# Layer 0's cross attention with its queries, keys and shifts held in SBUF instead of being rearranged through DRAM

## What was changed

Layer 0's cross attention no longer stores or loads anything. Four stages, each of one chunk and one half of the heads (eight heads), take the place of the split queries. In a stage the queries are a plain fp32 matmul, copied to SBUF with 8 heads of 16 on the 128 partitions. The keys are copied eight times, each copy masked to one head. The maxima come from fp32 matmuls over 64 partitions each (two row groups, 308 columns each), the scores from fp32 matmuls over 32 partitions each (four row groups, 512 columns each). The shift is transposed in bf16, copied to SBUF, and added to the scores by a bf16 matmul against a selecting matrix, also in row groups. The exponentials are taken two heads at a time over 1024 columns. A stage holds two units of four heads. Layer 1's context projections, which ran among the first units, now run behind the last one; the second halves of layer 1's context and MLP preparations move to other steps on GpSimd.

```diff
+        head = STK[:, 0].rearrange("p h n -> p (h n)")
+        headf = head.bitcast(F32)
+        QT = headf[:, 0:NQ * CH].rearrange("p (s n) -> p s n", s=NQ)
+        KM0 = headf[:, NQ * CH:NQ * CH + CT * HPM * L].rearrange("p (m h n) -> p m h n", m=CT, h=HPM)
+        SEL = head[:, 6656:6656 + 2 * L].rearrange("p (e n) -> p e n", e=2)
+        NP, NT0 = STK[:, 1, 0:NQ, :], STK[:, 1, NQ:2 * NQ, :]
...
+        def pe_head_q(pe, s):
+            c, m = divmod(s, CT)
+            if s == 0:
+                pe.wait_ge(ld["wq"], 16)
+            if s == 1:
+                pe.wait_ge(*H0["h_maxed"].at(TPC - 1))
+            if s > 1:
+                pe.wait_ge(*H0["h_maxed"].at(TPC * s))
+            for ct in range(CT):
+                pe.wait_ge(*A0[c]["xf"].at(ct + 1))
+                last = nc.tensor.matmul(PS[:, head_bank(s), :], RAW[:, 0, ct * D + m * P:ct * D + (m + 1) * P],
+                                        A0[c].xf[:, ct, :], start=(ct == 0), stop=(ct == CT - 1))
+            last.then_inc(H0["q_mm"].sem, 1)
+        def pe_head_smax(pe, j):
+            s, t = divmod(j, TPC)
+            m = s % CT
+            if t == 0:
+                pe.wait_ge(*H0["q_sb"].at(s + 1))
+                pe.wait_ge(*H0["km_pool" if m else "km_dve"].at(1))
+            pe.wait_ge(*H0["h_maxed"].at(j if j > TPC else j - 1))
+            for b in range(2):
+                half = slice(b * P // 2, (b + 1) * P // 2)
+                last = nc.tensor.matmul(PS[:, hsmax_pair(j) + b, 0:QUAD * L], QT[half, s, t * P:(t + 1) * P],
+                                        KM0[half, m, QUAD * b:QUAD * (b + 1), :].rearrange("p h n -> p (h n)"),
+                                        start=True, stop=True)
+            last.then_inc(H0["h_smax"].sem, 1)
+        def pe_head_rows(pe, s):
+            pe.wait_ge(s_identb, 1)
+            pe.wait_ge(*H0["h_split"].at(4 * (s + 1)))
+            pe.wait_ge(*C0["t_used"].at(turn0["nt", s]))
+            if s == 0:
+                pe.wait_ge(*A0[1]["xf"].at(CT))
+            for t in range(TPC):
+                last = nc.tensor.transpose(PS[:, 7, t * P // 2:(t + 1) * P // 2].bitcast(BF16),
+                                           NP[:, s, t * P:(t + 1) * P], identb[:])
+            last.then_inc(C0["t_ready"].sem, 1)
+        def pe_head_scores(pe, u):
+            s, e = divmod(u, 2)
+            m = s % CT
+            pe.wait_ge(s_sel, 1)
+            pe.wait_ge(*C0["t_used"].at(turn0["nt", s] + 1))
+            if u == 0:
+                pe.wait_ge(*cx[0]["c_v"].at(1))
+                pe.wait_ge(*H0["h_maxed"].at(TPC))
+            pe.wait_ge(*C0["exped"].at(QUAD * u))
+            for r in range(QUAD):
+                part = slice(r * P // 4, (r + 1) * P // 4)
+                nc.tensor.matmul(PS[0:L, 2 + r, :], KM0[part, m, 2 * r + e, :], QT[part, s, :], start=True, stop=False)
+            for r in range(QUAD):
+                part = slice(r * P // 4, (r + 1) * P // 4)
+                nc.tensor.matmul(PS[0:L, 2 + r, :], SEL[part, e, :], NT0[part, s, :], start=False, stop=True
+                                 ).then_inc(C0["st"].sem, 1)
+        def pe_cross_values(pe, u):
+            pe.wait_ge(*C0["exped"].at(QUAD * (u + 1)))
+            pe.wait_ge(*C0["os"].at(u))
+            for i, h in enumerate(unit_heads(u)):
+                last = nc.tensor.matmul(PS[VW * i:VW * i + VW, 6, :], VCP[:, 0, h, :],
+                                        PT[0:L, (QUAD * u + i) % EXPS, :], start=True, stop=True)
+            last.then_inc(C0["pv"].sem, 1)
+        def pe_cross_out(pe, u):
+            pe_out_transposes(pe, C0, u, TPC, turn0["out", u])
+        def pe_cross_stage(pe, s):
+            j = TPC * (s + 1)
+            ahead = s + 1 < NQ
+            if ahead:
+                pe_head_q(pe, s + 1)
+            pe_head_rows(pe, s)
+            if not ahead:
+                join(pe, H0, "h_maxed q_sb")
+                pe.wait_ge(*C0["t_used"].at(turn0["out", 3] + 1))
+                pe_transposes(P0[0])
+            pe_head_scores(pe, 2 * s)
+            if ahead:
+                pe_head_smax(pe, j)
+            if s:
+                pe_cross_values(pe, 2 * s - 1)
+            if ahead:
+                pe_head_smax(pe, j + 1)
+            else:
+                pe_project(pe, P0[0], WB_P0, 0)
+            if s:
+                pe_cross_out(pe, 2 * s - 2)
+            if ahead:
+                pe_head_smax(pe, j + 2)
+                pe_head_smax(pe, j + 3)
+            pe_head_scores(pe, 2 * s + 1)
+            pe_cross_values(pe, 2 * s)
+            if s:
+                pe_cross_out(pe, 2 * s - 1)
...
+        def act_head_q(act, s):
+            act.wait_ge(*H0["q_mm"].at(s + 1))
+            nc.scalar.copy(QT[:, s, :], PS[:, head_bank(s), :]).then_inc(H0["q_sb"].sem, 1)
+        def act_head_rows(act, s):
+            act.wait_ge(*C0["t_ready"].at(turn0["nt", s] + 1))
+            nc.scalar.copy(NT0[:, s, :], PS[:, 7, 0:CH // 2].bitcast(BF16)).then_inc(C0["t_used"].sem, 1)
+        def act_head_exps(act, u):
+            for e in range(0, QUAD, 2):
+                k = QUAD * u + e
+                act.wait_ge(*C0["st"].at(k + 2))
+                act.wait_ge(*C0["pv"].at((k + 1 - EXPS) // QUAD + 1))
+                nc.scalar.activation(PT[0:L, k % EXPS:k % EXPS + 2, :], PS[0:L, 2 + e:4 + e, :], ACT.Exp, scale=SCALE
+                                     ).then_inc(C0["exped"].sem, 2)
+        def act_cross_stage(act, s):
+            if s + 1 < NQ:
+                act_head_q(act, s + 1)
+            act_head_rows(act, s)
...
+        def dve_head_max(dve, j):
+            s, t = divmod(j, TPC)
+            dve.wait_ge(*H0["h_smax"].at(j + 1))
+            nc.vector.tensor_reduce(
+                hmax[:, s, t * HPM:(t + 1) * HPM].rearrange("p (b i) -> p b i", b=2),
+                PS[:, hsmax_pair(j):hsmax_pair(j) + 2, 0:QUAD * L].rearrange("p b (i n) -> p b i n", n=L),
+                AX.X, ALU.max, negate=True).then_inc(H0["h_maxed"].sem, 1)
+        def dve_cross_out(dve, u):
+            back = PS[:, 7, :].rearrange("p (t i w) -> p t i w", t=TPC, i=QUAD)
+            dve.wait_ge(*C0["t_ready"].at(turn0["out", u] + 1))
+            rc = rec[:, 0:TPC * QUAD].rearrange("p (t i) -> p t i", t=TPC)
+            nc.vector.reciprocal(rc, back[:, :, :, HD]).then_inc(C0["recd"].sem, 1)
+            dve.wait_ge(*C0["recd"].at(u + 1))
+            c, (m, e) = u // NQ, divmod(u % NQ, 2)
+            out = XA[:, c, 0:TPC, m * P:(m + 1) * P].rearrange("p t (i e d) -> p t i e d", i=QUAD, e=2)[:, :, :, e, :]
+            nc.vector.tensor_tensor(
+                out, back[:, :, :, 0:HD],
...
+        def pool_head_split(pool, s):
+            pool.wait_ge(*H0["h_maxed"].at(TPC * (s + 1)))
+            if s == 0:
+                pool.wait_ge(s_np, 1)
+            part = NP[:, s, :].rearrange("p (a x) -> p a x", x=P // 4)
+            top = hmax[:, s, :].rearrange("p (a e) -> p a e", e=2)
+            left = nres[:, 0:TPC * HPM].rearrange("p (a e) -> p a e", e=2)
+            done = H0["h_split"]
+            if s:
+                pool.wait_ge(*done.at(4 * s))
+            pool_copy(part[:, :, 0:4:3], top).then_inc(done.sem, 1)
+            pool.wait_ge(*done.at(4 * s + 1))
+            nc.gpsimd.tensor_tensor(left, top, part[:, :, 0:4:3], ALU.subtract).then_inc(done.sem, 1)
+            pool.wait_ge(*done.at(4 * s + 2))
+            pool_copy(part[:, :, 1:5:3], left).then_inc(done.sem, 1)
+            pool.wait_ge(*done.at(4 * s + 3))
+            nc.gpsimd.tensor_tensor(part[:, :, 2:6:3], left, part[:, :, 1:5:3], ALU.subtract).then_inc(done.sem, 1)
...
+                if r < 3:
+                    sp.wait_ge(*split["w_low"].at(2 * r + 2))
+                    sp.dma_start(RAW[:, raw_slot(k):raw_slot(k) + 2, :], w_d[:, k:k + 2, :]
+                                 ).then_inc(ld[f"wr1_{r}"], 16)
+                else:
+                    sp.wait_ge(*split["w_low"].at(ROUND - 1))
+                    sp.dma_start(RAW[:, ROUND - 1, :], w_d[:, k, :]).then_inc(ld[f"wr1_{r}"], 16)
+                    join(sp, H0, "q_mm")
+                    sp.dma_start(RAW[:, 0, :], w_d[:, k + 1, :]).then_inc(ld[f"wr1_{r}"], 16)
...
+            pe_warm_bank(4, 3)
+            pe_head_q(pe, 0)
+            pe_context(pe, 0, 5, "v")
+            pe_head_smax(pe, 0)
+            pe_head_smax(pe, 1)
...
+            join(pe, cx[0], "c_ks")
             pe_norm_transposes(pe, A0[1])
+            pe_head_smax(pe, 2)
+            pe_head_smax(pe, 3)
+            for s in range(NQ):
+                pe_cross_stage(pe, s)
+            pe_cross_values(pe, UNITS - 1)
+            pe_cross_out(pe, UNITS - 2)
+            join(pe, C0, "exped")
             pe_context(pe, 1, 4, "tr")
+            pe_cross_out(pe, UNITS - 1)
+            pe_context(pe, 1, 4, "k")
+            pe_context(pe, 1, 4, "v")
+            pe_norm_transposes(pe, M0[0])
...
+            for s in range(NQ):
```

(157 more changed lines are left out.)

340 lines of the change are left out of this document (91 added, 249 removed).

## What the kernel has to compute

```python
# layer 0: cross attention to the context, then an MLP
q = (layernorm(x) @ Wq)               # 16 heads of 16
k, v = split(layernorm(y) @ Wkv)      # y: 77 x 192
attn = softmax(q @ k.T * 16 ** -0.5)  # per head
x = x + (attn @ v) @ Wproj + bproj
x = x + gelu(layernorm(x) @ W1 + b1) @ W2 + b2
# layer 1: self attention, cross attention, MLP
x = x + mha(layernorm(x), layernorm(x))
x = x + mha(layernorm(x), context)
x = x + gelu(layernorm(x) @ W1 + b1) @ W2 + b2
```

## Where the time went without the edit

| | |
|---|---|
| median of 3 runs | 267.41 us (265.87 to 268.26) |
| the profiled execution's own time | 268.01 us |
| its span on the slowest core | 266.2 us (cores 260.2 to 266.2) |
| PE busy | 237.2 us, 89% |
| PE weight loads busy | 159.3 us, 60% |
| VectorE busy | 150.5 us, 57% |
| ScalarE busy | 137.1 us, 52% |
| GpSimd busy | 104.4 us, 39% |
| chain that ended last | PE 59%, DMA 12%, VectorE 11%, ScalarE 5% |

### One profiled run, no edit

One profiled execution on the slowest core, in us unless ns is written; L12 is line 12 of the kernel. 1 busy time (PEld: TensorE's weight loads), 2 busy tenths in 40 slices (PEclk: granted clock), 3 DMA queues, 4 the chain that ended last, 5 costly groups with the idle time before them and its releaser, 6 DMA issues.

```text
span 266.2 us, 4755 instructions; the slowest of 8 cores (260.2 to 266.2 us)
## 1 busy us (share of the span) xinstructions
PE 237.2 (89%) x1710; PEld 159.3 (60%) x1710; DVE 150.5 (57%) x300; ACT 137.1 (52%) x264; POOL 104.4 (39%) x176
## 2 busy tenths in 40 slices
PE   7698785789987999999999797999999879899994
PEld 5486553344745998987896353644444434676594
DVE  0596272454665647365538747477799435584531
ACT  1246403576693338446761324477887760264361
POOL 5128746567064069623001134150387752100300
PEclk9999997999996899999999977999999999999999
DMA  5984684824200000000384963526500000000001
GB/s 115 312 291 133 195 229 119 210 84 161 83 13 2 0 2 0 0 4 1 89 185 120 218 141 101 139 61 155 246 1 1 6 0 0 2 0 2 0 4 39
DMA packets 11059, 23.06 MB, mean 87 GB/s; under 512 B 2670, under 2 KB 7867, under 8 KB 10331
## 3 DMA queue, kind: packets, MB, share of 16 engines
q1 hardware_dynamic: 11035, 22.75, 30.7%
HBM read 18.58 MB, written 3.92 MB: 85 GB/s over the span
## 4 chain that ended last, share of the span: by engine, by line
PE 59%; DMA 12%; DVE 11%; ACT 5%; SPq 4%; issue 4%; POOL 2%; DVEq 0%; ACTq 0%; POOLq 0%
PE PS L385 6%; DMA VWT<-weights 6%; PE PS L386 6%; PE PS L387 6%; PE PS L637 6%; PE PS L611 5%; PE PS L596 5%; DMA q_parts<-PARTS 4%; PE PS L484 3%; PE PS L481 3%; PE PS L480 3%; PE PS L553 3%; PE PS L528 3%; PE PS L585 2%; DVE nmax L1042 2%
## 5 line engine op out<-in xcount | busy, mean ns | idle before, releaser
L818 ACT ACTIVATE PTG<-PS 128x512 f32<-128x512 f32 x64 | 34.8, 596 | 4.7 <-PE PS L611 4.1
L1094 POOL TENSOR_SCALAR var_eps<-mv 128x4 f32<-128x4 f32 (+1 forms) x8 | 2.1, 269 | 81.2 <-DVE mv L853 37.2
L1042 DVE TENSOR_REDUCE nmax<-PS 128x2 f32<-128x1024 f32 x24 | 29.1, 1221 | 8.1 <-PE PS L596 8.1
L934 DVE TENSOR_TENSOR GHL<-PTG,GHL 128x512 fp32r<-128x512 f32 (+1 forms) x23 | 16.4, 712 | 25.1 <-ACT GHL L768 25.1
L385 PE MATMUL PS<-XTH,WH 128*128 128x512 f32 (+1 forms) x66 | 26.1, 395 | 3.6 <-DVE XTL L869 3.6
L596 PE MATMUL PS<-STK,QS 112*128 112x512 bf16 x64 | 23.8, 396 | 1.9 <-DVE nmax L1042 1.8
L386 PE MATMUL PS<-XTH,WL 128*128 128x512 f32 (+1 forms) x66 | 25.4, 385 | 0.0
L387 PE MATMUL PS<-XTL,WH 128*128 128x512 f32 (+1 forms) x66 | 25.4, 384 | 0.0
L611 PE MATMUL PS<-QS,STK 115*128 115x256 bf16 x128 | 23.6, 276 | 0.9 <-DVE nmax L1042 0.9
L785 ACT ACTIVATE PTG<-PS 77x512 f32<-77x512 f32 x32 | 17.3, 592 | 11.6 <-PE PS L528 11.3
L761 ACT ACTIVATE PTG<-PS,colv 128x512 f32<-128x512 f32 (+1 forms) x24 | 14.8, 617 | 16.3 <-PE PS L387 15.8
(11 more groups left out here) (160 smaller groups left out, 515.0 us busy)
## 6 DMA issues: line engine op xcount, KB each, us to landing
STK<-q_parts SPq DMA_DIRECT2D x8, 384.0 KB, 4.8
STK<-k_parts SPq DMA_DIRECT2D x8, 384.0 KB, 5.0
VWT<-weights SPq DMA_DIRECT2D x4, 512.0 KB, 3.7
PARTS<-weights_mlp SPq DMA_DIRECT2D x1, 2048.0 KB, 7.7
VWT<-weights SPq DMA_DIRECT2D x1, 1792.0 KB, 15.8
q_parts<-PARTS SPq DMA_DIRECT2D x12, 128.0 KB
k_parts<-PARTS SPq DMA_DIRECT2D x12, 128.0 KB
QS<-q_parts SPq DMA_DIRECT2D x4, 384.0 KB, 7.3
```

The source lines that it names most:

```text
L818: nc.scalar.activation(PT[:, k % EXPS, :], PS[:, st_bank(s, e), :], ACT.Exp, scale=SCALE).then_inc(C1["exped"].sem, 1)
L1042: nc.vector.tensor_reduce(nmax1[:, c, q, j:j + 2], PS[:, smax_bank(m):smax_bank(m) + 2, :], AX.X, ALU.max, negate=True).then_inc(C1["maxed ...
```

## Timing with the edit

The edit cost 2.5% of the run time.

The kernel takes 273.85 us (273.59 to 274.87, 4 runs) against 267.58 us (265.87 to 268.26): the ratio is 1.025, with a 95% interval of 1.020 to 1.031. It is slower by 6.3 us between the medians, by 6.7 us if the ratio is taken. The forecast was 260.5 us, with a range of 254 to 267. Runs in which the cores of one die show a lower granted clock than the others and take longer are left out of every ratio.

The account below looks back on a forecast made before the run. DRAM round trips, then a loop with TensorE nearly full, bound the path to the MLP. Scores near 25 us, three stages to 56.5, the last near 67, plus 8: MLP at about 75 instead of 81.8, so 260.5 us, range 254 to 267.

Parts of the forecast that it names:

- The DRAM traffic held the start: Start of layer 0: the queries' DRAM round trips hold the chain, one from 36.0 to 43.0 us; the change removes them.
- What holds it next: Before the first scores: weights land at 20.4 us, GpSimd's splits take about 4 us, so scores can start near 25 us.
- The row groups share time: Scores on TensorE: four fp32 matmuls of 512 columns in different row groups take 1.06 us together, as column groups do.
- The way to 294 us: Strongest counter-case: row groups don't run side by side, costing 34 us in all, about 294 us; chance of any slowdown 0.11.
- A stage of 10.5 us: One stage: queries 2.1, maxima 2.6, scores 2.7, values 2.1, transposes and shift rows 1.5; 11 us, some 10.5 with overlap.
- The first stage like the others: First scores near 25 us to 56.5 us: three such stages, with no separate time for the first.
- The last stage and the tail of 18.5 us together: From 56.5 us: last stage ends near 67, values, layer 1's context and norm work add 8; MLP starts at about 75.
- What follows shifts with the start: From the MLP's start on: nearly the same work, shifted by 7 us.

## Review

### Why the prediction was wrong

The main cause of the measured outcome is the fp32 work that the change puts on TensorE in place of bf16 work. With the masked queries and keys in bf16 and the clock held up by filler matmuls the kernel took 261.8 us, below the 267.6 of the kernel before; in fp32, with filler matmuls too, it took 271.9. The first three stages took 27.9 and 37.4 us in these two, at a granted clock of 1.00 in both, so the precision of the scores and maxima is worth 9.5 us there. In the whole kernel it is 10.0 us between the two times, or 7.7 if each is set against the runs of the kernel before beside it; the whole loss is 6.3 to 6.7. It isn't the only thing that can take the loss away: with the fp32 work left as it is, VectorE reading half of the keys and layer 1's context projections in the first stage brought the MLP's start from 87.3 to 80.2 us in the median, where the kernel before has 81.5. The forecast had priced the fp32 work nearly right. What it lacked are waits, and what they did to the clock.

- **The DRAM traffic held the start: right. What holds it next: wrong, and the number close by luck.** The forecast had the first scores near 25 us, held by the weights' landing and by GpSimd, which splits a weight block and then the first shift. Over the cores they came at 25.1 to 29.6 us, median 26.0; on core 1 at 26.0 against 42.7 before. But GpSimd had split its block and waited 0.8 to 4.7 us, on every core, for VectorE's maxima. The chain went through the maxima and VectorE's read of the last (0.81 us), the next stage's query matmuls (1.98), the shift's transposes (0.38) and a wait of 0.72 us for its copy.
- **The row groups share time: right.** Four fp32 matmuls over 32 rows each, 512 columns, took 1.10 us together, forecast 1.06. One matmul of that width over 128 rows took 0.94, so this trace shows 4 x 0.94 / 1.10 = 3.4 times. The Trainium skill, "TensorE: Matmul & The Clock Gate", Part 3, gives 3.07 times for four row tiles of 512 columns; for this kernel the measured 3.4 counts. The way to 294 us, row groups one after another, didn't happen.
- **A stage of 10.5 us: wrong, and this is the step that failed.** The gross sum of its terms, 11 us, was near TensorE's measured 10.7. But half a microsecond was taken off for overlap, and no wait was put in. The maxima of all tiles but the first four go through one pair of banks, so matmuls (0.79 us) and the wait for VectorE's read (0.90) take turns, 1.69 us where nothing stands between; the sum counted 0.64. With one such full wait, a short one of 0.32 and 0.99 for ScalarE's copies of the queries and the shift, a stage took 12.9 us. Reading only half of the keys, which shortens a turn to 1.37 us, gave 0.7 us in each of the second and third stages.
- **The first stage like the others: wrong.** It has no values or transposes to put between its maxima, and the clock fell to half behind the waits: 15.2 us on the slowest core, 14.0 to 14.1 on six others. Filler matmuls in those gaps kept the granted clock at 1.00 instead of 0.77 and cut the stage to 12.5 us on all cores. The kernel took 2.0 us less by the times, 4 by the ratios (1.010 instead of 1.025). The three stages took 40.2 us on the slowest core, forecast 31.5: of the 8.7 between, 2.7 is this fall, most of the rest the waits. The Trainium skill, same page, Part 1, has throttling as the default state that activity releases; the filled and the unfilled stage, 1.00 and 0.77, agree with that.
- **The last stage and the tail of 18.5 us together: too short.** From the last stage's first scores to the MLP it took 22.3 us on the slowest core. Layer 1's context projections, which used to run while the first scores waited for DMA, now stand behind the last unit, partly at half clock (0.66 from 80 to 90 us). Core 0, whose granted clock was 1.00 there, took 20.05 us, so the fall is 2.2 of the 22.3. With the projections moved into the first stage it took 18.0 us, also at 1.00, and the first stage 0.76 us more than with filler matmuls: at the full clock the place is worth about 1.3 us. The MLP's start came 2.7 us forward in the median and the ratio fell to 1.012; the rest of that is the clock, which the moved work also held up in the first stage of six cores.
- **What follows shifts with the start: nearly right.** The start of the MLP moved by 5.8 us in the median and the time by 6.3; from that start to the end of its span a core took 1.2 us more in the median, for which no cause is shown.

Against the kernel before, on core 1: 16.7 us won ahead of the first scores, 23.2 us lost between them and the MLP. The loop before did maxima and scores in bf16 on 112 stacked rows, in 3.93 us for four heads; the stage needs 12.9 for eight. That is 5.0 us more per stage. The 3.1 us by which bf16 shortens it at full clock is the largest part. The rest, by an estimate from the same timelines, is the stage's two query matmuls of 1.9 us: the loop had none, and the kernel before did all of them ahead of its first scores, by 29.4 us.

### What to carry to other kernels

When a round trip through memory is traded for wider arithmetic, compare the new work and the new waits with the loop that stays, not with the waiting that goes: here three stages paid for the removed traffic and more. Where a producer and a consumer take turns on one buffer, count the producer's work plus the wait for the consumer as one term, and take the wait off only where other work stands in it. Making a stage lighter is worth little if its gaps then lower the clock: look at the granted clock of the stretch before believing a small gain, and look at it on every core.

### What the runs showed of the hardware that was not expected

- Less work lowered TensorE's clock: with bf16 scores and maxima and nothing in the gaps the cores' mean granted clock was 0.920 to 0.947, against 0.949 to 0.974 in fp32, and the kernel took 269.2 us (one run, 1.002 times the kernel before); the same kernel with matmuls that nobody reads took 261.8 (0.981 times).
- The clock fell although no wait in that stretch was as long as a microsecond: behind two waits of 0.90 us between groups of matmuls of 0.79 us the same group took 1.29 and then 1.40 us. With 0.83 us of filler matmuls in each wait the granted clock was 1.00 on all eight cores.
- A bf16 set of four row groups of 512 columns took 0.41 us where fp32 took 1.10, and a tile's maxima 0.30 instead of 0.79, with half the records: an fp32 matmul shows as two.
